# The last expert of a mixture-of-experts stage: copies, result rows and second layer moved by one or two tiles

## The diff under test

In the last expert alone: ScalarE copies both halves of W2 right behind the first activation (before: one half behind each of tiles 1 and 2), and writes the rows of expert 29 behind tile 1 (before: 3) and those of expert 30 behind tile 5 (before: 6). VectorE subtracts its half of W2 behind tile 0 (before: 2) and reads the sums of expert 30 behind tile 3 (before: 4). TensorE transposes the results of expert 29 behind tile 1 (before: 2), and runs the second layer of expert 31 from tile 5 on, behind the transposes of expert 30, instead of from tile 4 on and ahead of them; one more of its tiles is left for the end.

```diff
@@ ScalarE
-                    if (m == 1 or m == 2) and not first:
+                    if m == 0 and last:
+                        for k in range(KD):
+                            w2_high(e, b, k)
+                    if (m == 1 or m == 2) and not first and not last:
                         w2_high(e, b, m - 1)
-                    if m == 3 and (not isinstance(e, int) or e > 1):
+                    if m == (1 if last else 3) and (not isinstance(e, int) or e > 1):
                         weighted(e - 2, b)
-                    if m == 6 and last:
+                    if m == 5 and last:
                         weighted(E - 2, 0)
@@ VectorE
-                    if m == 2 and not first:
+                    if m == (0 if last else 2) and not first:
                         w2_low(e, b)
-                    if m == 4 and last:
+                    if m == 3 and last:
                         take_y(E - 2)
@@ TensorE
                             second_layer(e - 1, 1 - b, 2 * m)
                             second_layer(e - 1, 1 - b, 2 * m + 1)
-                        else:
-                            second_layer(e, b, m - MF // 2)
-                        if m == 2:
+                        if m == 1:
                             to_tokens(e - 2)
                         if m == 5:
                             wait(pe, yt_taken, SJ * (e - 1))
                             to_tokens(e - 1)
+                        if m > MF // 2:
+                            second_layer(e, b, m - MF // 2 - 1)
                     return
@@
-            for m in range(MF // 2, MF):
+            for m in range(MF // 2 - 1, MF):
                 second_layer(E - 1, 1, m)
```

## The program it belongs to

```python
xe = jnp.zeros((E, C, D), x.dtype).at[flat_e, pos_d].add(x_rep, mode='drop')
he = jax.nn.gelu(jnp.einsum('ecd,edf->ecf', xe, w1) + b1[:, None, :], approximate=False)
ye = jnp.einsum('ecf,efd->ecd', he, w2) + b2[:, None, :]
y_flat = ye[flat_e, jnp.minimum(pos, C - 1)] * valid[:, None].astype(x.dtype)
y = (y_flat.reshape(T, K, D) * w[..., None]).sum(axis=1)
```

## Where the time went without the edit

| | |
|---|---|
| time, median of 3 runs | 1040.31 us (1039.16 to 1042.67) |
| profiled execution: time, span | 1039.04 us, 1037.2 us |
| PE (TensorE) busy | 975.9 us, 94% |
| DVE (VectorE) busy | 833.2 us, 80% |
| ACT (ScalarE) busy | 564.8 us, 54% |
| POOL (GpSimd) busy | 526.6 us, 51% |
| granted TensorE clock, mean | 0.991 |
| start of expert 31's first activation | 996.37 us |

### Its profile

How to read it: one execution, slowest core, us unless ns; L and a number is a source line. 1 busy time by engine, 2 the same in 40 slices (tenths; PEclk the granted TensorE clock), 3 DMA queues, 4 the chain that set the end, 5 groups by cost and what they waited for, 6 DMA issues and landing times.

```text
span 1037.2 us, 24230 instructions
## 1 busy us (share of the span) xinstructions
PE 975.9 (94%) x8847; PEld 873.7 (84%) x8847; DVE 833.2 (80%) x1855; ACT 564.8 (54%) x1024; POOL 526.6 (51%) x415
## 2 busy tenths in 40 slices
PE   1889999999999999998889999999999999999983
PEld 1658888888788888886749999999999999999983
DVE  4766989889888989877558888888888888988861
ACT  3435455545455465534325676667666766676641
POOL 4142638282745547443231665565556555655554
PEclk9999999999999999999989999999999999999997
DMA  8774110111111110003052655765676567656622
GB/s 264 188 165 105 35 39 33 50 55 41 62 42 52 42 37 26 18 5 108 28 164 100 183 178 169 211 181 175 172 211 180 176 172 211 174 175 178 207 63 33
DMA packets 52060, 122.04 MB, mean 118 GB/s; under 512 B 9796, under 2 KB 36222, under 8 KB 43795
## 3 DMA queue, kind: packets, MB, share of 16 engines
q1 hardware_dynamic: 32307, 101.22, 30.5%
q0 software_dynamic: 19680, 19.82, 10.0%
HBM read 90.60 MB, written 33.36 MB: 120 GB/s over the span
## 4 chain that ended last, share of the span: by engine, by line
PE 86%; DVE 5%; POOL 2%; ACT 2%; issue 2%; DMA 1%; SPq 0%; POOLq 0%; ACTq 0%; DVEq 0%
PE bank L1329 78%; PE bank L1698 2%; PE bank L1689 2%; ACT an L572 1%; DVE sm L1033 1%; POOL small L488 1%; PE bank L1337 1%; PE bank L1556 1%; PE bank L1578 1%; POOL xe L517 1%; PE bank L1667 1%; DVE a L1186 1%; PE bank L1343 1%; PE bank L1640 1%; DMA Gw<-gate_w 0%
## 5 line engine op out<-in xcount | busy, mean ns | idle before, releaser
L788 ACT ACTIVATE he<-bank,B 128x308 f32<-128x308 f32 x256 | 132.7, 518 | 175.5 <-PE bank L1329 171.0
L525 POOL TENSOR_TENSOR W2l<-W,W2h 128x1024 fp32r<-128x1024 f32 x31 | 97.8, 3155 | 180.6 <-ACT W2h L765 180.6
L1306 DVE CAST heh<-he 128x308 fp32r<-128x308 f32 x256 | 137.1, 535 | 64.1 <-ACT he L788 63.9
L539 POOL DMA_INDIRECT out<-yw,meta x96 | 158.0, 1646 | 35.2 <-issue 30.3
L1329 PE MATMUL bank<-xeh,W1h 128*128 128x308 f32 x512 | 162.8, 318 | 1.6 <-issue 1.6
L1329 PE MATMUL bank<-heh,W2h 128*128 128x308 f32 x512 | 155.7, 304 | 3.0 <-DVE yT L1289 3.0
L1329 PE MATMUL bank<-hel,W2h 128*128 128x308 f32 x512 | 155.9, 305 | 0.0
L1329 PE MATMUL bank<-xel,W1h 128*128 128x308 f32 x512 | 155.8, 304 | 0.0
L1329 PE MATMUL bank<-heh,W2l 128*128 128x308 f32 x512 | 155.5, 304 | 0.0
L1329 PE MATMUL bank<-xeh,W1l 128*128 128x308 f32 x512 | 155.1, 303 | 0.0
L1308 DVE TENSOR_TENSOR hel<-he,heh 128x308 fp32r<-128x308 f32 x256 | 122.7, 479 | 8.8
(11 more groups left out here) (245 smaller groups left out, 2341.8 us busy)
## 6 DMA issues: line engine op xcount, KB each, us to landing
W<-w SPq DMA_DIRECT2D x64, 1024.0 KB, 5.7
xe<-pl SPq DMA_DIRECT2D x1, 10062.0 KB
xr<-xe SPq DMA_DIRECT2D x32, 314.4 KB
pe_tab<-positions SPq DMA_DIRECT2D x8, 512.0 KB, 4.7
out<-hf SPq DMA_DIRECT2D x8, 512.0 KB, 3.2
out<-yw,meta POOLq DMA_INDIRECT x96, 6.7
Win<-w_in SPq DMA_DIRECT2D x1, 1364.0 KB
xe<-pl,slot POOLq DMA_INDIRECT x64
```

The costliest lines, as they stand in the source:

```text
L525: pool.tensor_tensor(W2l[b][:, t, :], W2[:, t, :], W2h[b][:, t, :].bitcast(f32), ALU.subtract).then_inc(w2l_also, 1)
L539: pool.indirect_dma_start(out, bass.IndirectOffsetOnAxis(ap=meta[b][0:SR[j], j, 0:1].bitcast(i32), axis=0), yw[b][0:SR[j], j, :], None, co ...
L788: act.activation(he[:, m % 2, :], bank[m % 4][:, 0:C], ACT.Gelu, bias=B1_col(e, m)).then_inc(h1_taken, 1)
L1306: dve.tensor_copy(heh[b][:, m, :], he[:, m % 2, :]).then_inc(heh_set, 1)
```

## Expected

TensorE was taken to bound the stream of experts, GpSimd's scatter of expert 31 the end. That scatter starting 3.9 us earlier gave 1040.3 - 3.9 = 1036.4 us, range 1034.9 to 1038.4; chances 0.67 faster, 0.29 same, 0.04 slower.

## Timing with the edit

The kernel needs nearly the same time, 0.47% less.

| | before | after |
|---|---|---|
| time, median of 11 runs each | 1040.78 us | 1037.40 us |
| ratio, 95% interval | | 0.9953 (0.9939 to 0.9967), so 4.9 us less (3.4 to 6.3) |
| span of the profiled execution | 1037.2 us | 1037.0 us |
| expert 31's first activation starts at | 996.37 us | 999.97 us |
| from there to the end of the span | 40.83 us | 37.03 us |

The ratio is not that of the medians, which lie 3.4 us apart; the means of the same runs, 1041.66 and 1036.83 us, lie 4.8 us apart. The runs of one kernel spread by 4 to 5 us, so what the change itself is worth is read from the last row of the table.

The account below looks back on a forecast made before the run.

Parts of the forecast that it names:

- TensorE's hole fills: Last expert: tile 5's first layer fills TensorE's 2.65 us wait; expert 31's rows written near 1020.6 instead of 1023.26.
- Scatter 29 starts some 4 us earlier: GpSimd, last expert: expert 29's rows written near 1002.9 instead of 1006.84, its scatter starting some 4 us earlier.
- Scatter 30 goes by scatter 29's landing and not by its rows any more: GpSimd: expert 30's rows come well before that landing, so its scatter starts near 1012.6 instead of 1017.18.
- Scatter 31 goes by its rows: Kernel's end: scatter starts 0.84 us after expert 31's rows, at 1021.4 instead of 1025.27, 3.9 us less.
- What follows stays: Kernel's end: what comes after the start of expert 31's scatter was to stay as before.
- The other side: Rival: the 2.0 us rows-to-scatter gap is GpSimd's own; only TensorE's 2.65 us come off, time 1037.7; no separate chance given.

Follow-up runs that it names:

- the first four experiments: Hole filled alone, ratio 0.9993 to before; scatter 29 early alone, 1.0004; whole change with W2 copy back, 1.0007; hole filled alone with scatter 30 left out, 0.9954.
- five runs of one kernel: Whole change but for the rows of expert 29, put back as before: ratio to before 0.9967 from 5 runs, 0.9991 when taken again with 12.

## Looking back

### Why the prediction was right

The prediction was 1036.4 us, 3.9 us less; measured were 1037.40 us and a ratio of 0.9953 (0.9939 to 0.9967), or 4.9 us less (3.4 to 6.3; the medians lie 3.4 us apart). In the traces the stretch from the last expert's first activation to the end, which is free of the spread of the stages before it, is 3.80 us shorter (37.03 instead of 40.83 us). The forecast of the time is 1.0 us low; it took its gain off the median of three runs, 1040.3 us, where eleven gave 1040.78.

**The main cause.** The kernel ends with three indirect DMAs for each of the experts 29, 30 and 31 (scatter 29, 30 and 31) that add rows to the same output. Each set waits for the one before to have landed and for the rows of its own expert, and scatter 29 stands behind GpSimd's half of W2's low part in its queue as well. The change lets the first issue of scatter 31 start 4.1 us earlier (24.84 instead of 28.90 us into the stretch), because all gates of that chain moved: GpSimd's half of W2, the rows of expert 29, those of expert 30 and those of expert 31. With one part put back nothing measurable of the gain is left: with W2's copy and VectorE's half of its low part back the ratio to before was 1.0007 (0.9990 to 1.0024), with the rows of expert 29 back 0.9991 (0.9978 to 1.0005), with the second layer of expert 31 and the rows of expert 30 back 1.0004 (0.9989 to 1.0019), and with only those two changed 0.9993 (0.9978 to 1.0007). The rows of experts 30 and 31 were put back only together, so what late rows of expert 31 alone would cost is not shown.

**TensorE's hole fills.** The prediction let tile 5's first layer fill the 2.65 us that TensorE waited for VectorE to read expert 30's sums. It did: no wait for them is left, and expert 31's rows are written 2.9 us earlier. But the hole alone is worth nothing: with it filled and scatter 29 where it was, the rows of expert 31 lay there 4.9 us until scatter 30 had landed.

**Scatter 29 starts some 4 us earlier.** Predicted near 4, measured 3.9 (7.39 instead of 11.32 us into the stretch). Rows of expert 29 were predicted at 1002.9 and came at 1002.90, with the 3.60 us taken off by which the profiled execution reached this stretch later. The forecast shows no working for this step, so a hit that close is luck in part. Nor does it say why the W2 copy has to move: with the copy back behind tiles 1 and 2 the rows of expert 29 were there early and lay for 5.1 us, since GpSimd had 3.23 us of W2 ahead of scatter 29.

**Scatter 30 goes by scatter 29's landing and not by its rows any more.** Predicted near 1012.6, measured 1012.73 on the same footing.

**Scatter 31 goes by its rows.** Predicted to start at 1021.4, 0.84 us behind them; measured 1021.21, 0.85 behind. The rows came 0.24 us earlier than forecast (1020.36 instead of 1020.6). The landing of scatter 30 was predicted to allow a start at 1020.7, and it nearly set the time: it shows 0.4 us after the rows, and the profile puts GpSimd's wait, 3.07 us behind its last issue, down to it. Where scatter 31 had long had its rows and waited for the landing alone, that wait was 2.67 to 2.86 us in six profiles, and with scatter 30 left out altogether scatter 31 started at 24.94 us, no earlier; so it was the rows.

**What follows stays.** Not quite: from the first issue of scatter 31 to the end it took 12.19 us instead of 11.93, the 0.26 us by which the stretch gained less than the start of that scatter (3.80 against 4.06). The runs do not show why. It about cancels the 0.24 us of the rows, so that the predicted 3.9 us and the measured 3.80 agree better than these two steps.

**The other side.** The prediction named as its strongest counter-case that the 2.0 us between expert 31's rows and its scatter before were GpSimd's own. With scatter 30 left out the gap was 0.85 us and the stretch 4.1 us shorter than in the same order with scatter 30 in (36.93 against 41.07 us), so it was the landing.

The Trainium skill, on the page "DMA: Bandwidth & Descriptors", section "Rules for kernel authors", says why the wait cannot simply go: an accumulating DMA reads its destination and writes it later, and another write to the same bytes in between is lost, so one waits for the earlier DMA's semaphore. No run here took that wait away with the scatter in. The section "Anatomy of one DMA — SWDGE (gpsimd) path" of the same page of the Trainium skill puts the fixed cost of a DMA issued by GpSimd at about 2.0 us, most of it the confirmation of the write; the traces here, with rows added to the output, show GpSimd waiting 2.47 to 3.38 us behind its last issue, and these are the numbers to plan with for this kernel.

### What to carry to other kernels

At a kernel's end look for the serial chain and list all gates of each link: here queue order, rows and landing held the scatters to nearly the same times (before, GpSimd was through with W2 10.45 us into the stretch and the rows of expert 29 were written at 10.47, both gates of scatter 29), so that moving some of them was worth nothing measurable and moving all was worth 3.80 us, 0.37% of the time (0.47% by the ratio of the runs). A wait that the profile shows on the busiest engine (2.65 us of TensorE) is not worth its length until what stands behind it is free; compute the time at which each gate opens, and the gain is the change of the latest. Where the time of a whole run spreads by several us from stages that the change does not touch, measure the stretch from a marker just ahead of the change as well as the time.

### What was not expected

The wait for a landing varies between executions of nearly the same order: behind scatter 29's last issue 2.47 us (before and after), 2.48, 2.69, 2.79, 2.81, 3.21 and 3.38 in the other runs. In the run with only the hole filled that alone took back the 0.8 us that should have been left. What makes it vary was not tried and stays open.

The stages ahead of the last expert spread more than the change is worth: the 35 runs of before that stood beside the first four experiments went from 1038.73 to 1045.61 us, and five runs of one kernel gave a ratio of 0.9967 where twelve gave 0.9991.

GpSimd's half of W2 took 2.46 to 2.48 us in the four profiles with the early W2 copy and 3.23 us in the four without it. What makes the difference was not tried either.
